# Expert stage of a transformer kernel: routed tiles scatter weighted rows to a place per choice and token; the shared phase loads them in order and POOL adds them

## The chip, the cores and the metric

One core of a Trainium2 chip. The engines are TensorE (PE, with its weight loads listed as PEld), VectorE (DVE), ScalarE (ACT), GpSimd (POOL) and SyncE (SP), which only issues DMAs. The metric is the device time of one execution in microseconds; the median of several runs is compared.

## The reference

Sixteen images of 32x32 tokens with 128 channels pass through a window attention block with an MLP (L0), a Nystrom attention (L1_attn) and an expert layer (L1_ffn). Only the last matters here:

```python
hs = gelu(einsum('td,nfd->ntf', t, sw1) + sb1[:, None, :])        # 2 shared experts, 512 hidden
shared = einsum('ntf,ndf->td', hs, sw2) + sb2.sum(axis=0)
probs = softmax(t @ gate_w.T + gate_b)                            # 8 routed experts
top_v, top_i = top_k(probs, 2)
cw = zeros_like(probs).at[arange(T)[:, None], top_i].add(top_v)
hr = gelu(einsum('td,efd->etf', t, rw1) + rb1[:, None, :])
oe = einsum('etf,edf->etd', hr, rw2) + rb2[:, None, :]
routed = einsum('etd,te->td', oe, cw)                             # only the 2 chosen have a weight
t = t + shared + routed
```

There are 16 x 1024 = 16384 tokens, each with two routed experts, so 32768 rows of routed work.

## The kernel before

The program runs in stages with a barrier between them: setup, window attention, MLP, landmarks, pinv, mix, experts. The diff touches the last two.

**Mix stage** (`phase_mix`). It works on tiles of 128 tokens, eight per image. Beside the attention output it normalises the tokens (`xn`), computes the gate, and ranks the experts (`rank`, 0 and 1 are the two chosen). DVE makes `cwl` (the weights by expert), `wts` (the two chosen weights per token) and the positions `posf`: a place in `xs_dram`, where each expert has a region of 33 tiles of 512 rows. POOL cuts each normalised token into a float16 high and low half (`xt16`) and scatters the rows of 512 bytes with 256 indirect DMAs (line 1738), 16 per image, one per choice and 128 tokens. The residual with the biases goes to `res_dram`.

**Expert stage** (`phase_experts`). Every engine runs through 540 chunks in the same order. A chunk is 128 hidden units for 512 rows: three hidden matmuls (lines 2357 to 2359), gelu on ACT into `g32` (2205), its float16 half `ghi` on ACT or DVE (2210 or 2301), the residual `glo` on DVE (2303), and twelve output matmuls (2376 to 2380). Matrix operands are split into high and low float16 halves, hence three matmuls for each product. PE's order is written out by hand: `hidden(c + 2)` stands ahead of `output(c)`, so a chunk's gelu and split have two chunks of matmuls to hide behind. First come 71 routed tiles (`NR`) of 4 chunks with 512 rows of one expert each; a small computation at the start of the stage fills a table of each tile's expert and place in `xs_dram`, and SP writes zero rows behind each expert's last row. SP loads a tile with a DMA transpose; DVE evacuates the result into `yo` one chunk into the next tile (`keep`, 2271); SP stores it to `ys_dram` in the order of tiles. In the first eight tiles DVE also works out where each token's two results lie in `ys_dram` (`packed`, 2257 to 2264).

Then come 32 shared groups of 8 chunks with 512 tokens each. DVE adds a group's result onto the residual in `acc` (`shared_sum`, 2279). POOL gathers the group's routed rows with eight indirect DMAs of 128 rows each (line 2189), each issued after one `glo`, and DVE adds them with their weights in eight operations of 128x128 spread over chunks 2 to 5 of the next group (`routed_sum`, 2290). SP loads the residuals and stores the sums.

## Time and profile before

| | |
|---|---|
| median of 3 runs | 3271.81 us (3254.0 to 3293.57) |
| span of the profiled execution | 3453.3 us |
| PE busy, share of the span | 2938.2 us, 85% |
| DVE | 2361.2 us, 68% |
| ACT | 1551.4 us, 45% |
| POOL | 1310.6 us, 38% |
| mean granted clock of PE | 0.879 of full |
| gathers (line 2189) | 256, 251.9 us on POOL |
| scatters of the mix stage (line 1738) | 256, 269.2 us on POOL |

The profiled execution is one execution under the recorder; its span, from the first to the last instruction, lies 181.5 us above the median of the runs. Busy times leave out register, semaphore and DMA-issuing instructions of SP. Times of matmuls are starts as recorded and modelled ends. In the rows of the trace, "idle before" is the time that the engine stood still ahead of an instruction, with what ended it.

### The profile page before, as it was taken

The page shows a single profiled execution, that of the slowest core. Times are in us where ns is not written, and L with a number is a line of the kernel's source. Part 1 is how long each engine was busy: PE and PEld are TensorE (multiplying, and loading weights), DVE is VectorE, ACT ScalarE, POOL GpSimd, SP SyncE. Part 2 cuts the span into 40 slices and gives each one's busy share as a digit, 9 for nine tenths or more (in the row PEclk, how much of TensorE's full clock was granted, in tenths as well). Part 3 has the DMA queues.
Part 4 walks back from the last instruction along what each step waited for, and adds up shares of the span by engine and source line. Part 5 has one row for each costly group of instructions (what it writes and reads, how often), then busy time and mean ns, then how long its engine had stood idle before and what let it go on. Part 6 is the DMA issues. An engine that isn't in the chain of part 4 may idle for free. (4 is left out here: it accounts for less than half of the span.)

```text
span 3453.3 us, 96795 instructions
## 1 busy us (share of the span) xinstructions
PE 2938.2 (85%) x35815; PEld 2159.3 (63%) x35815; DVE 2361.2 (68%) x6126; ACT 1551.4 (45%) x3112; POOL 1310.6 (38%) x1616
## 2 busy tenths in 40 slices
PE   2999999997997999988887887788829999988887
PEld 1666666665774777778855665556616666655554
DVE  3587698793555888867867676667636777666666
ACT  1475576673442333320043332323306677666665
POOL 0476576673331111100025555556550000155555
PEclk9597698796997999989998777867859999999999
DMA  3011111101221000000011111111123434322222
GB/s 114 22 40 38 38 41 39 39 29 36 71 73 43 19 24 18 18 2 4 3 30 42 45 43 35 41 39 43 43 64 84 97 95 97 85 76 79 75 78 70
DMA packets 282520, 170.58 MB, mean 49 GB/s; under 512 B 94716, under 2 KB 269192, under 8 KB 281864
## 3 DMA queue, kind: packets, MB, share of 16 engines
q1 hardware_dynamic: 265736, 131.53, 13.7%
q0 software_dynamic: 16384, 33.59, 3.2%
q8 instruction: 266, 4.36, 0.5%
q14 instruction: 134, 1.10, 0.1%
HBM read 75.13 MB, written 71.30 MB: 42 GB/s over the span
## 5 line engine op out<-in xcount | busy, mean ns | idle before, releaser
L2303 DVE TENSOR_TENSOR e_glo<-e_g,e_ghi 128x512 f16<-128x512 f32 x540 | 373.7, 692 | 251.2 <-ACT e_ghi L2210 190.8
L2205 ACT ACTIVATE e_g<-psum,b 128x512 f32<-128x512 f32 x540 | 370.2, 688 | 291.4 <-PE psum L2359 233.2
L2189 POOL DMA_INDIRECT e_got<-ys_dram,e_idx x256 | 251.9, 984 | 615.3 <-DMA ys_dram<-e_yo 423.8
L2376 PE MATMUL psum<-w2hi,e_ghi 128*128 (+1 forms) x2160 | 401.1, 221 | 72.6 <-DVE e_glo L2303 59.7
L2378 PE MATMUL psum<-w2lo,e_ghi 128*128 (+1 forms) x2160 | 395.8, 221 | 2.9 <-issue 2.9
L2380 PE MATMUL psum<-w2hi,e_glo 128*128 (+1 forms) x2160 | 396.0, 221 | 2.3 <-issue 2.3
L2376 PEld LDWEIGHTS psum<-w2hi,e_ghi 128*128 128x128 f16 x2160 | 212.8, 99 | 207.4 <-DVE e_glo L2303 89.9
L1738 POOL DMA_INDIRECT xs_dram<-m_xt,m_idxl x256 | 269.2, 1052 | 110.5 <-issue 72.5
L485 POOL TENSOR_TENSOR pT<-pT,rpbx 128x512 f32<-128x512 f32 x128 | 162.7, 1271 | 225.2 <-ACT pT L533 225.2
L2378 PEld LDWEIGHTS psum<-w2lo,e_ghi 128*128 128x128 f16 x2160 | 213.2, 99 | 36.8 <-issue 6.1
L2210 ACT ACTIVATE e_ghi<-psum,b 128x512 f16<-128x512 f32 x334 | 228.1, 683 | 0.0
L2380 PEld LDWEIGHTS psum<-w2hi,e_glo 128*128 128x128 f16 x2160 | 213.3, 99 | 4.2 <-issue 4.2
L2024 PEld LDWEIGHTS psum<-m_zd,m_p1T 128*128 128x128 f32 x1024 | 146.8, 221 | 88.0 <-issue 59.7
L2024 PE MATMUL psum<-m_zd,m_p1T 128*128 128x34 f32 x1024 | 154.0, 300 | 45.1 <-issue 31.5
L1973 PE MATMUL psum<-m_klm,m_qT 128*128 128x512 f32 x256 | 181.4, 801 | 0.0
L700 PEld LDWEIGHTS psum<-vd,pT 128*64 128x64 f32 x4096 | 159.3, 163 | 27.9 <-issue 27.6
L1754 ACT ACTIVATE m_p1T<-psum 128x512 f32<-128x512 f32 x128 | 76.4, 597 | 216.4 <-PE psum L1965 156.9
L700 PE MATMUL psum<-vd,pT 128*64 128x18 f32 x4096 | 172.6, 231 | 0.0
L601 DVE TENSOR_REDUCE mx<-psum 128x16 f16<-128x1024 f32 x128 | 155.9, 1218 | 19.5 <-PE psum L666 18.9
L1814 DVE RECIPROCAL m_r<-psum 128x8 f32<-128x8 f32 x128 | 26.2, 205 | 187.2 <-PE psum L2024 171.3
L533 ACT ACTIVATE pT<-psum 128x512 f32<-128x512 f32 x256 | 139.3, 600 | 21.2 <-PE psum L683 20.4
L1764 ACT ACTIVATE m_e<-m_e 128x512 f32<-128x512 f32 x128 | 80.9, 632 | 143.4 <-DVE m_e L1806 141.3
(329 smaller groups left out, 7663.7 us busy)
## 6 DMA issues: line engine op xcount, KB each, us to landing
ys_dram<-e_yo SPq DMA_DIRECT2D x71, 256.0 KB
xT<-in_xT SPq DMA_DIRECT2D x16, 512.0 KB, 3.8
xw<-in_x SPq DMA_DIRECT2D x16, 512.0 KB, 4.7
f_xm<-x_dram SPq DMA_DIRECT2D x32, 256.0 KB, 2.8
mid_dram<-f_xm SPq DMA_DIRECT2D x32, 256.0 KB
l_t<-mid_dram SPq DMA_DIRECT2D x16, 512.0 KB
m_t<-mid_dram SPq DMA_DIRECT2D x16, 512.0 KB
res_dram<-m_rest SPq DMA_DIRECT2D x16, 512.0 KB
```

Source lines behind the costliest of these rows:

```text
L485: gp.tensor_tensor(p, p, e, ALU.mult).then_inc(pe_ok.sem, 1)
L700: i = pe.matmul(bank(7)[half(w), 2 * (HD + 1) * h:2 * (HD + 1) * (h + 1)], pT[:, q.odd, j, w, N * g:N * g + N], vd[:, q.u, 2 * q.odd + w, ...
L1738: gp.indirect_dma_start(out=xs, out_offset=bass.IndirectOffsetOnAxis(idxl[w.odd][:, k, t:t + 1], 0), in_=xt16[w.odd][:, t].rearrange("p h ...
L1973: pe.matmul(bank(2 + q.r), qT[q.odd][:, q.t * P:(q.t + 1) * P], klm[q.odd][:].rearrange("p h l -> p (h l)"), start=True, stop=True)\
L2024: i = pe.matmul(bank(6)[:, n * h:n * h + n], p1T[:, j.r, h, :], zd[j.odd][:, h].rearrange("p a d -> p (a d)"), start=True, stop=True)
L2189: gp.indirect_dma_start(out=got[:, q % 2, k, t, :], out_offset=None, in_=ys, in_offset=bass.IndirectOffsetOnAxis(idx[:, q // 2, i:i + 1], 0))\
L2205: ac.activation(g32[:, c % 4, :], bank(c % 4), ACT.Gelu, bias=bias, scale=1.0 / WSCALE)\
L2210: ac.activation(ghi[:, c % 4, :], bank(c % 4), ACT.Gelu, bias=bias, scale=1.0 / WSCALE)\
L2303: ve.tensor_tensor(glo[:, c % 4, :], g32[:, c % 4, :], ghi[:, c % 4, :], ALU.subtract)\
L2376: pe.matmul(o, ghi[:, c % 4, g], w2hi[:, e, f, :], start=first and t == 0, stop=False, skip_group_check=True)
L2378: pe.matmul(o, ghi[:, c % 4, g], w2lo[:, e, f, :], start=False, stop=False, skip_group_check=True)
L2380: i = pe.matmul(o, glo[:, c % 4, g], w2hi[:, e, f, :], start=False, stop=True, skip_group_check=True)
```

## The change

The row that the mix stage scatters for a token grows from 512 to 576 bytes: the two float16 halves, the eight expert weights (`cwl`) and eight places (`place`, rank of the expert times 16384 plus the token). `wts` and `posA` go. In the expert stage SP loads, beside each tile's transpose, the last 64 bytes of its rows (`meta`). DVE reads the tile's expert into a register, makes the tile's row numbers (`idx`, the place or, for zero rows, a spare row of the tile), and evacuates the result with the row's weight. POOL scatters the four times 128 rows to `ys_dram`, whose first 32768 rows are now in the order of choice and token. In the shared part SP loads two blocks of 512 rows of `ys_dram` and the residual for each group, POOL adds the three, and DVE adds the group's result in one operation. The gathers, the weighted sums on DVE and the address arithmetic (`packed`) go. `LEAD`, a number of shared groups ahead of the routed tiles, is 0.

```diff
-        rconst = sb("rconst", [P, 18 + NR + 32])
+        rconst = sb("rconst", [P, 18 + NR])
...
+        xs16 = xs.bitcast(F16)
+        ys = nc.dram_tensor("ys_dram", [2 * NB * T + NR * TG, C], F32).ap()
...
+                row = [sb(f"m_row{k}", [P, NP, ROW], I32) for k in range(2)]
+                xt16 = [x[:].bitcast(F16) for x in row]
+                cwl = [x[:].bitcast(F32)[:, :, C:C + NE] for x in row]
+                place = [x[:].bitcast(F32)[:, :, C + NE:ROW] for x in row]
...
+                                    known(gp, gate, w, 16)
                                     known(gp, xtok_ok, w)
...
                                         out=xs, out_offset=bass.IndirectOffsetOnAxis(idxl[w.odd][:, k, t:t + 1], 0),
-                                        in_=xt16[w.odd][:, t].rearrange("p h c -> p (h c)"), in_offset=None)\
+                                        in_=row[w.odd][:, t], in_offset=None)\
...
-                            known(ve, cwT_ps, y - NP)
-                            ve.tensor_tensor(cwl[:], mk16[:], lg[:], ALU.mult).then_inc(gate.sem, 1)
-                            ve.tensor_tensor(wprod[:].rearrange("p k t e -> p k (t e)"),
...
-                            ve.tensor_reduce(wts[:, y.image(), :], wprod[:].rearrange("p k t e -> p (k t) e"), X, ALU.add)
+                            known(ve, xtok_ok, y)
+                            ve.tensor_tensor(cwl[y.odd], mk16[:], lg[:], ALU.mult).then_inc(gate.sem, 1)
+                            ve.scalar_tensor_tensor(out=place[y.odd], in0=rank[:], scalar=float(NB * T),
+                                                    in1=tok[:, y.image(), :].unsqueeze(2).to_broadcast([P, NP, NE]),
+                                                    op0=ALU.mult, op1=ALU.add).then_inc(gate.sem, 1)
...
+                        for s in range(NR):
                             f = sp.value_load(tab[0:1, 1, s:s + 1], min_val=0, max_val=NE * RJ)
                             if s >= 3:
...
+                                sp.wait_ge(h_ps, last_chunk[group_of["routed", s - 3]] + 1)
+                            sp.dma_start_transpose(xt[:, s % 3], xs16[bass.ds(f * TG, TG), 0:2 * C]).then_inc(xt_in[s % 3], 16)
+                            if s >= 4:
+                                sp.wait_ge(evac_ok, group_of["routed", s - 4] + 1)
+                                sp.wait_ge(idx_ok, s - 3)
+                            sp.dma_start(meta[:, s % 4], xs[bass.ds(f * TG, TG), C:ROW].rearrange("(t p) c -> p t c", p=P))\
+                                .then_inc(meta_in[s % 4], 16)
...
+                        def rest_in(i):
+                            q = finals[i]
+                            if i >= 3:
+                                sp.wait_ge(out_ok[i % 3], 16 * (i // 3))
+                            sp.dma_start(got[:, i % 3, 0], rows(ys, q)).then_inc(r_in[i % 3], 16)
+                            sp.dma_start(got[:, i % 3, 1], rows(ys, NQ + q)).then_inc(r_in[i % 3], 16)
+                            sp.dma_start(acc[:, i % 3], rows(flat, q)).then_inc(r_in[i % 3], 16)
+
                         for k in range(3):
-                            sp.wait_ge(out_ok[k], 16 * ((NQ - k + 2) // 3))
+                            sp.wait_ge(y_out[k], 64 * ((NR - k + 2) // 3))
+                        for i in range(3):
+                            rest_in(i)
...
-                                    gp.wait_ge(lo_ok, NRC + 2 * FC * q + 2 * t + k)
-                                    gp.indirect_dma_start(
-                                        out=got[:, q % 2, k, t, :], out_offset=None, in_=ys,
-                                        in_offset=bass.IndirectOffsetOnAxis(idx[:, q // 2, i:i + 1], 0))\
-                                        .then_inc(got_in[q % 2], 16)
+                                gp.indirect_dma_start(
+                                    out=ys, out_offset=bass.IndirectOffsetOnAxis(idx[:, s % 3, t:t + 1], 0),
+                                    in_=yo[:, s % 3, t, :], in_offset=None).then_inc(y_out[s % 3], 16)
+                        for i, q in enumerate(finals):
+                            gp.wait_ge(r_in[i % 3], 48 * (i // 3 + 1))
+                            a = acc[:, i % 3]
+                            gp.tensor_tensor(got[:, i % 3, 0], got[:, i % 3, 0], got[:, i % 3, 1], ALU.add).then_inc(pair_ok, 1)
+                            gp.wait_ge(pair_ok, i + 1)
+                            gp.tensor_tensor(a, a, got[:, i % 3, 0], ALU.add).then_inc(rest_ok, 1)
...
+                            ve.wait_ge(y_ps, last_chunk[n] + 1)
+                            if kind == "routed":
+                                col = ve.value_load(tab[0:1, 2, of:of + 1], min_val=0, max_val=NE - 1)
+                                ve.wait_ge(meta_in[of % 4], 16 * (of // 4 + 1))
+                                if of >= 3:
+                                    ve.wait_ge(y_out[of % 3], 64 * (of // 3))
+                                ve.tensor_tensor(idx[:, of % 3, :],
+                                                 wmeta[:, of % 4, :, bass.ds(col + NE, 1)].rearrange("p t o -> p (t o)"),
+                                                 spare[:, of, :], ALU.min).then_inc(idx_ok, 1)
+                                ve.scalar_tensor_tensor(out=yo[:, of % 3], in0=y.rearrange("p (t c) -> p t c", t=4),
+                                                        scalar=1.0 / WSCALE,
+                                                        in1=wmeta[:, of % 4, :, bass.ds(col, 1)].to_broadcast([P, 4, C]),
+                                                        op0=ALU.mult, op1=ALU.mult).then_inc(evac_ok, 1)
...
+                                ve.wait_ge(rest_ok, i + 1)
+                                a = acc[:, i % 3].rearrange("p t c -> p (t c)")
+                                ve.scalar_tensor_tensor(out=a, in0=y, scalar=1.0 / WSCALE, in1=a, op0=ALU.mult, op1=ALU.add)\
+                                    .then_inc(evac_ok, 1)
...
+                            if n >= 1 and c == first_chunk[n] + 1:
+                                evacuate(n - 1)
+                        evacuate(len(plan) - 1)
```

## Rows read from the trace of the kernel before

**Rows 1.** Busy time by stretch: PE, PEld, DVE, ACT, POOL, then PEclk, DMA

```profile
2800.00:2900.00 100.00, 98.83 (x1081) 68.41 (x1080) 72.45 (x126) 70.26 (x108) 0.00 (x0) 1.00 0.40 96
...
3100.00:3200.00 100.00, 83.86 (x866) 55.46 (x864) 66.22 (x138) 62.09 (x101) 54.75 (x57) 0.97 0.27 75
```

**Rows 2.** Order of time, the end: start, duration, instruction, idle before and releaser

```profile
3446.53 0.69 DVE L2279 SCALAR_TENSOR_TENSOR e_acc<-psum,e_acc 128x512 f32<-128x512 f32 x1 [0.94 <-PE psum L2380]
...
3450.69 0.37 SPq L2169 DMA_DIRECT2D out_dram<-e_acc  x1
```

**Rows 3.** Waits of PE, routed tiles, 2600 to 3003 us: total, times, longest

```profile
PE psum L2376 <- DVE e_glo L2303: 1.7, 4, 1.1
```

**Rows 4.** Waits of PE, shared groups, 3030 to 3440 us

```profile
PE psum L2376 <- DVE e_glo L2303: 53.3, 45, 2.1
```

**Rows 5.** DVE by line, 3015 to 3453 us: count, busy, mean ns, idle before

```profile
L2303 DVE TENSOR_TENSOR e_glo<-e_g,e_ghi 128x512 f16<-128x512 f32 x246 | 170.1, 692 | 119.8 <-ACT e_ghi L2210 72.2 <-ACT e_g L2205 22.4 <-issue 16.7
...
L2290 DVE SCALAR_TENSOR_TENSOR e_acc<-e_got,wts,e_acc 128x128 f32<-128x128 f32 x256 | 89.2, 349 | 5.0 <-DMA e_got<-ys_dram,e_idx 0.4
...
L2301 DVE CAST e_ghi<-e_g 128x512 f16<-128x512 f32 x62 | 26.9, 434 | 19.1 <-issue 10.3 <-ACT e_g L2205 8.8
...
L2279 DVE SCALAR_TENSOR_TENSOR e_acc<-psum,e_acc 128x512 f32<-128x512 f32 x32 | 21.9, 685 | 5.2 <-remote 3.6 <-PE psum L2380 1.6
```

**Rows 6.** Order of time, shared groups

```profile
3127.47 1.12 POOL L2189 DMA_INDIRECT e_got<-ys_dram,e_idx  x1 [0.31 <-issue]
...
3127.94 0.38 PE L2359 MATMUL psum<-lnT,w1lo 128*128 128x512 f16 x1
...
3129.26 0.38 PE L2359 MATMUL psum<-lnT,w1lo 128*128 128x512 f16 x1
...
3131.52 0.95 POOL L2189 DMA_INDIRECT e_got<-ys_dram,e_idx  x1 [0.30 <-issue]
...
3132.04 0.69 ACT L2205 ACTIVATE e_g<-psum,b 128x512 f32<-128x512 f32 x1 [3.00 <-PE psum L2359]
...
3134.40 0.95 POOL L2189 DMA_INDIRECT e_got<-ys_dram,e_idx  x1 [1.92 <-DVE e_glo L2303]
...
3135.30 0.38 PE L2359 MATMUL psum<-lnT,w1lo 128*128 128x512 f16 x1
```

**Rows 7.** Order of time, one routed tile

```profile
2803.72 0.69 DVE L2271 TENSOR_SCALAR e_yo<-psum 128x512 f32<-128x512 f32 x1
...
2804.78 0.69 DVE L2303 TENSOR_TENSOR e_glo<-e_g,e_ghi 128x512 f16<-128x512 f32 x1
...
2805.82 0.22 PE L2376 MATMUL psum<-w2hi,e_ghi 128*128 x1
...
2806.92 0.38 PE L2359 MATMUL psum<-e_xt,w1lo 128*128 128x512 f16 x1
...
2807.44 0.69 ACT L2205 ACTIVATE e_g<-psum,b 128x512 f32<-128x512 f32 x1
```

**Rows 8.** Waits of ACT in the mix stage, 1815 to 2577 us

```profile
ACT m_p1T L1754 <- PE psum L1965: 141.6, 55, 5.8
```

**Rows 9.** DVE by line, routed tiles, 2600 to 3010 us

```profile
L2271 DVE TENSOR_SCALAR e_yo<-psum 128x512 f32<-128x512 f32 x71 | 48.5, 683 | 0.0
...
L2264 DVE TENSOR_TENSOR e_posY<-e_posY,e_off 128x256 f32<-128x256 f32 x6 | 2.6, 426 | 0.2
```

**Rows 10.** DVE by line in the mix stage, 1815 to 2575 us

```profile
L1883 DVE TENSOR_REDUCE wts<-m_wprod 128x128 f32 (+1 forms) x15 | 4.3, 286 | 1.7 <-DVE m_wprod L1878 0.8
...
L1878 DVE TENSOR_TENSOR m_wprod<-m_sel,m_lg 128x128 f32<-128x128 f32 x15 | 4.3, 284 | 0.0
```

**Rows 11.** POOL by line, attention stage, 30 to 800 us

```profile
L485 POOL TENSOR_TENSOR pT<-pT,rpbx 128x512 f32<-128x512 f32 x126 | 160.2, 1272 | 220.6 <-ACT pT L533 220.6
```

**Rows 12.** DMA issues: queue, count, KB each, median us from issue to landing

```profile
f_xm<-x_dram SPq DMA_DIRECT2D x32, 256.0 KB, 2.8
```

**Rows 13.** POOL's scatters by line, mix stage

```profile
L1738 POOL DMA_INDIRECT xs_dram<-m_xt,m_idxl x256 | 269.2, 1052 | 110.5 <-issue 72.5 <-DVE m_idxl L1905 37.9
```

More of the change, by code:

```diff
@@ L23 @@
 F16 = mybir.dt.float16
+I32 = mybir.dt.int32
 ALU = mybir.AluOpType
@@ L48 @@
 RJ = 33
+LEAD = 0
+ROW = C + 2 * NE
 class Signal:
@@ L2054, in _, with phase_experts @@
                         tiles(pe, step)
-        def phase_experts(lnT, posA, wts):
-            NRC = NR * FC
+        def phase_experts(lnT, spare):
             NQ = 2 * NB
-            NC = NRC + NQ * 2 * FC
+            plan = [("shared", q) for q in range(LEAD)] + [("routed", s) for s in range(NR)] \
+                + [("shared", q) for q in range(LEAD, NQ)]
+            chunks = [(n, kind, of, e, f) for n, (kind, of) in enumerate(plan)
+                      for e in (range(1) if kind == "routed" else range(2)) for f in range(FC)]
+            NC = len(chunks)
+            first_chunk = [next(c for c, x in enumerate(chunks) if x[0] == n) for n in range(len(plan))]
+            last_chunk = [max(c for c, x in enumerate(chunks) if x[0] == n) for n in range(len(plan))]
+            group_of = {x: n for n, x in enumerate(plan)}
+            finals = []
+            for q in range(LEAD, NQ):
+                finals.append(q)
+                if q - LEAD < LEAD:
+                    finals.append(q - LEAD)
             with ExitStack() as c1:
@@ L2194, in _ @@
                     @block.scalar
                     def _(ac):
-                        ac.wait_ge(tab_ok, 2)
-                        for c in range(NC):
-                            e, f = place(c)
-                            if routed(c) and f == 0:
-                                own = ac.value_load(tab[0:1, 0, c // FC:c // FC + 1], min_val=0, max_val=NX - 1)
-                            bias = b1[:, own if routed(c) else e, f:f + 1]
+                        for c, (n, kind, of, e, f) in enumerate(chunks):
+                            if kind == "routed" and f == 0:
+                                if of == 0:
+                                    ac.wait_ge(tab_ok, 3)
+                                own = ac.value_load(tab[0:1, 0, of:of + 1], min_val=0, max_val=NX - 1)
+                            bias = b1[:, own if kind == "routed" else e, f:f + 1]
@@ L2295, in _ @@
+                        for c, (n, kind, of, e, f) in enumerate(chunks):
                             ve.wait_ge(g_ok, c + 1)
@@ L2335, in _ @@
                         j.then_inc(tab_ps, 1)
-                        pe.wait_ge(tab_ok, 2)
+                        pe.wait_ge(tab_ok, 3)
                         own = {}
                         def hidden(c):
-                            e, f = place(c)
+                            n, kind, of, e, f = chunks[c]
                             if c >= 4:
@@ L2361, in output @@
                         def output(c):
-                            e, f = place(c)
-                            n = group(c)
-                            first = f == 0 and e == 0
-                            if routed(c):
-                                e = own[c // FC]
-                            if first and 2 <= n:
-                                if n - 2 < NR:
-                                    pe.wait_ge(yo_ok, n - 1)
-                                else:
-                                    pe.wait_ge(sum_ok, SUMS * (n - 2 - NR) + 1)
+                            n, kind, of, e, f = chunks[c]
+                            first = c == first_chunk[n]
+                            if kind == "routed":
+                                e = own[of]
+                            if first and n >= 2:
+                                pe.wait_ge(evac_ok, n - 1)
                             pe.wait_ge(lo_ok, c + 1)
@@ L2441, in host_arrays @@
     p = np.arange(P)
+    nb = I["x"].shape[0]
     tile_of = p % 32
```

231 lines of the change are left out of this document (74 added, 157 removed).

## Prediction

> **What bounds the kernel now.** I began with the page's totals and its forty slices. TensorE (PE) is busy for 85% of a span of 3453.3 us, and the diff touches only two stages near the end, so I cut those into stretches [rows 1]. In the first of them the 71 routed tiles run: PE is busy for 99% of such a stretch, POOL does nothing. In the second, up to the last evacuation at 3446.53 us [rows 2], the 32 shared groups run: PE falls to 84%, POOL is busy for over half, and no other engine comes near full. One chunk (three hidden and twelve output matmuls) costs 100 / (1081/15) = 1.39 us in the routed part and 100 / (866/15) = 1.73 us in the shared part. The 256 shared chunks therefore cost 0.34 x 256 = 87 us more than they would at the routed pace. That is what a change here could win.
>
> The waits say who holds PE up: in the routed part output matmuls waited 1.7 us on the residual subtraction e_glo [rows 3], in the shared part 53.3 us [rows 4]. DVE itself isn't full. Per group of 8 chunks it needs 8 x 0.692 + 2 x 0.434 + 0.685 + 8 x 0.349 = 9.9 us [rows 5] of the 13.8 us that a group takes. So I followed one late subtraction back in the order of time [rows 6]. A chunk's last hidden matmul begins at 3129.26 and ends at 3129.64, and its gelu starts only at 3132.04, with ACT idle for 3.00 us before it and the profile naming PE as what it waited for: PE's result was announced 2.4 us late. Around it POOL issued four gathers back to back, from 3127.47 to 3131.52, some 0.30 us apart, and then paused for 1.92 us. In the routed part the same gelu starts 2807.44 - 2807.30 = 0.14 us after such a matmul's end [rows 7]. In the mix stage, where POOL issues 256 scatters, ACT waited 141.6 us on one kind of PE result, up to 5.8 us at a time [rows 8], which looks the same. So the trace ties this lag to POOL's indirect DMAs, gathers and scatters alike, and to nothing else of the shared part. It doesn't show a mechanism.
>
> **The change part by part.** It takes the 256 gathers out of the shared part and puts 71 x 4 = 284 scatters into the routed part, which is the full part.
>
> (a) Routed evacuation. One scaling of 683 ns [rows 9] becomes a minimum over 128x4 (the nearest row, over 128x128, takes 284 ns [rows 10]) and a scalar_tensor_tensor out of PSUM (685 ns for that shape [rows 5]). The expert number is read into a register ahead of them. No row shows such a read on DVE; its subtraction of 0.69 us runs meanwhile, so I cost the read at nothing; uncovered I put it at 0.35 us, half of that subtraction. I take 0.3 us per tile on DVE, the minimum with its gap. Behind it in DVE's order stand the cast and subtraction of the third chunk, for which PE waits next: in one tile the subtraction started at 2804.78 after the evacuation at 2803.72, ended at 2805.47, and PE used it at 2805.82 [rows 7]. Those 0.35 us cover part of it. I take 0.2 us x 71 = +14 us, from 0 (all covered) to 0.65 x 71 = +46 (read exposed). The added waits, on the row's own weights and on the scatter of three tiles before, stand in the same place; the weights are loaded four tiles ahead, the scatter has some 11 us, so they cost nothing unless POOL falls behind.
>
> (b) The address arithmetic in the first tiles goes: fifteen operations of at most 0.43 us, 6 us of DVE [rows 9], mostly covered: -2 us, from -6 to 0.
>
> (c) The routed sums in the shared part go: 256 x 0.349 = 89 us of DVE [rows 5], eight per group. They matter only where DVE is late: with two of them a chunk takes DVE 0.692 + 0.70 = 1.39 us, and one such chunk has a cast too (1.82 us), against PE's 1.32 us between equal matmuls (3127.94 to 3129.26 [rows 6]). The excess adds up to some 0.8 us per group, of which 0.35 to 0.45 us are covered: 0.4 x 32 = -12 us, from -20 to 0.
>
> (d) The lag. Of the 87 us, 75 are left for the gathers: 0.29 us each. 284 scatters at that price cost 82 us in the routed part: net +7 us. Bounds: -75 if scatters cost PE nothing there; upward, over one run of four gathers without a pause three chunks took 3135.30 - 3129.26 = 6.04 us in place of 3 x 1.39, which is 1.87 us lost [rows 6], and a tile issues exactly such a run, so 71 x 1.87 - 75 = +58. I take the mean price, since PE's slack and the pace of issue differ little on average.
>
> (e) POOL's two additions per group take 2 x 1.27 us [rows 11] of some 11 us, alone on POOL. DVE's fast casts can meet them: +3 us, 0 to +10.
>
> (f) The tail. Now the last evacuation runs from 3446.53 to 3447.2 and the last store starts at 3450.69, behind eight sums [rows 2]; after the change the store follows that evacuation: -3 us.
>
> (g) Mix stage. Per image DVE loses operations of 284 and 286 ns and a small copy and gains one, at most of the same size [rows 10]: some -0.4 x 16 = -6 at best, and DVE is seldom what is awaited there: -2 us, up to +4, since the choice of experts now also waits for POOL to have cut the rows (issued four steps before). Two more constant loads and zero rows of 576 instead of 512 bytes: +1 us.
>
> (h) SP gets 71 small loads of 64 bytes per row and loses 71 stores; both are issued ahead of need. The first shared evacuation waits for the last scatters, three loads and two additions: by my estimate 2.8 us to the evacuation (two chunks), 5.4 for the scatters, 2.8 each for their landing and the loads (the median of a 256 KB load elsewhere [rows 12]) and 2.5 for the additions, 16.3 us in all, against the 12.5 us of nine chunks and some 2 us of DVE's work before it is due. The gathers that it replaces have a like wait, so I put 0.
>
> The sum is 14 - 2 - 12 + 7 + 3 - 3 - 2 + 1 = +6 us on the 3453.3 us of the profiled execution. That execution lies 181.5 us above the median of 3271.81 us, so the recording, or this execution, holds something that timed runs don't; the lag may be part of it. If timed runs have no lag, (d) is 0 on both sides and the sum is -1. Either way no change that can be measured: 3278 us.
>
> On the recording, the Trainium skill (NOTIFIC — the notification-queue block, 7.1) says that the block that takes down an execution's events can stall the engines that report them. No run here shows whether that is this lag.
>
> **The rivals.** *Slower: four scatters in a row.* A tile issues its scatters without the pauses that a subtraction per gather gives now. If the 1.87 us of (d) hold for every tile and in timed runs, the sum is 14 - 2 - 12 + 58 + 3 - 3 - 2 + 1 = +57: 3329 us. For it: delays come in the back-to-back stretch. Against: most of it may be the recording's. It decides once a tile loses over about 1.5 us ((33 + 1 + 75)/71). Chance 0.24.
>
> *Faster: scatters are harmless beside routed work.* ACT has less to do per routed tile and recovers sooner; the shared part gets its 75 us: 14 - 2 - 12 - 75 + 3 - 3 - 2 + 1 = -76, 3196 us. Against it stands the mix stage's wait. Chance 0.17.
>
> *POOL becomes the bound.* Back to back a scatter takes 0.95 + 0.30 us if it is like a gather [rows 6], on the mean 1.052 + 0.30 [rows 13]; four make 5.0 to 5.4 us against a tile of 5.56 us. If each of a tile's two casts of 0.43 us [rows 5] holds one up, it is 5.9 to 6.3 us: 71 x 0.45 = +32, in which (a) is hidden: 3271.8 + 6 - 14 + 32 = 3296 us. Chance 0.12. The Trainium skill (SBUF — State Buffer, Who interferes with whom) has such a rule: a fast-mode copy on VectorE shuts GpSimd out from writing its DMA descriptors until it ends; the scatters' mean of 1.052 us, above the 0.95 of an undisturbed gather, would agree.
>
> **How the numbers follow.** Forecast 0.45, rivals 0.24, 0.17 and 0.12, and 0.02 for anything else. 1% (33 us) is about what a measurement of this kernel can tell from no change; its three runs span 40 us. Faster by over 1% is most of the second rival and a little of the forecast's own spread: 0.19. Slower by over 1% is most of the first rival, a third of the POOL case and some of (a)'s upper bound: 0.33. The rest, 0.48, is no change. The range from 3215 to 3338 takes in the forecast, the POOL case and the first rival's centre, and leaves out its far side and most of the faster case.
>
> **What would show it.** The routed stretches would fall below 98% PE with output matmuls waiting on e_glo, while the shared ones rise to 97% or more and 1.35 to 1.4 us per chunk; gelu starts after hidden matmuls would lag in the routed part and not in the shared part. POOL's scatters should stand 4 per tile with idle time between tiles; none there means that POOL is the bound. A routed part that keeps 1.39 us per chunk means that (d) is wrong on the fast side; tiles over 7.2 us, on the slow side.

## The result, and the profile after

The changed kernel takes 3309.35 us (median of 20 runs, 3258.26 to 3354.8), the kernel before 3278.42 us beside it (20 runs): a ratio of 1.0114, interval 1.0072 to 1.0156. The medians differ by 30.9 us; the ratio compares only the faster runs of each kernel, and says some 37 us slower, inside the predicted range and just past the 1% that the prediction called measurable.

The trace of the changed kernel tells another story at first sight. Its span is 3264.8 us, 188.5 us *shorter* than the traced execution of before. Windows of 100 us, with the columns of [rows 1], from the routed and the shared part:

```profile
2600.00:2700.00 100.00, 95.16 (x1008) 64.08 (x1006) 72.36 (x136) 65.11 (x101) 69.17 (x67) 1.00 0.49 96
3100.00:3200.00 100.00, 97.60 (x1085) 68.00 (x1083) 70.30 (x100) 81.30 (x128) 27.34 (x18) 1.00 0.33 97
```

The routed part fell from 99% PE to 95%, or from 1.39 to 100 / (1008/15) = 1.49 us a chunk. The shared part rose from 84% to 98%, to 100 / (1085/15) = 1.38 us a chunk. POOL is busy in the routed part now. These are the signs that the prediction gave for its forecast (below 98% in the routed part, 97% or more and 1.35 to 1.4 us a chunk in the shared part), and by these two traces the shared part wins far more than the routed part loses.

The start of the first gelu, of the first shared chunk's gelu and of the last chunk's gelu cut the stage into its parts (start, duration, instruction, idle before):

```profile
2471.66 0.69 ACT L2212 ACTIVATE e_g<-psum,b 128x512 f32<-128x512 f32 x1
...
2893.90 0.69 ACT L2212 ACTIVATE e_g<-psum,b 128x512 f32<-128x512 f32 x1 [0.53 <-PE psum L2328]
...
3258.51 0.69 ACT L2212 ACTIVATE e_g<-psum,b 128x512 f32<-128x512 f32 x1
```

Routed part 2893.90 - 2471.66 = 422.2 us (5.95 us a tile), shared part 364.6 us, tail to the end of the span 6.3 us: 793.1 us in all. In the trace of before the same cuts are:

```profile
2597.65 0.69 ACT L2205 ACTIVATE e_g<-psum,b 128x512 f32<-128x512 f32 x1
...
2995.09 0.69 ACT L2205 ACTIVATE e_g<-psum,b 128x512 f32<-128x512 f32 x1 [0.53 <-PE psum L2359]
...
3443.48 0.70 ACT L2205 ACTIVATE e_g<-psum,b 128x512 f32<-128x512 f32 x1
```

That is 397.4, 448.4 and 9.8 us, 855.7 in all. So by these two traces the expert stage is some 62.5 us faster, and by the runs the kernel is 37 us slower.

Groups of DVE in the changed kernel's routed part (67 of the 71 tiles, 2483 to 2882 us: count, busy, mean ns, idle before), the waits of PE (2475 to 2895 us), and POOL's scatters:

```profile
L2288 DVE TENSOR_TENSOR e_glo<-e_g,e_ghi 128x512 f16<-128x512 f32 x268 | 185.9, 694 | 101.0 <-ACT e_ghi L2217 96.2
L2286 DVE CAST e_ghi<-e_g 128x512 f16<-128x512 f32 x135 | 57.1, 423 | 0.0
L2265 DVE SCALAR_TENSOR_TENSOR e_yo<-psum,e_meta 128x512 f32<-128x512 f32 x67 | 46.3, 691 | 0.3 <-issue 0.3
L2262 DVE TENSOR_TENSOR e_idx<-e_meta,spare 128x4 int32<-128x4 f32 x67 | 11.0, 164 | 11.6 <-issue 11.4
```

```profile
PE psum L2341 <- DVE e_glo L2288: 12.9, 54, 0.6
```

```profile
L2187 POOL DMA_INDIRECT ys_dram<-e_yo,e_idx x269 | 280.9, 1044 | 149.7 <-DVE e_yo L2265 81.3 <-issue 68.5
```

To [rows 3] answers the PE wait: 1.7 us became 12.9. That is less than half of what the part loses; the ends of matmuls are modelled, and where the rest shows in PE's time isn't settled. DVE stands 11.6 us ahead of the minimum, for nothing that the profile shows ("issue"). The register read stands there in its order; after_early tests it. POOL stands 81.3 us waiting for an evacuated tile, so it isn't the bound. A hidden matmul and its gelu in the order of time, amid the scatters:

```profile
2655.52 0.38 PE L2328 MATMUL psum<-e_xt,w1lo 128*128 128x512 f16 x1
```

```profile
2656.04 0.69 ACT L2212 ACTIVATE e_g<-psum,b 128x512 f32<-128x512 f32 x1 [0.86 <-PE psum L2328]
```

The gelu starts 2656.04 - 2655.90 = 0.14 us after its matmul's end, as in [rows 7]. Of the gelus in this routed part for which ACT stood idle, none starts over 0.43 us after its last hidden matmul; in the shared part of the first trace of before, 67 start over 0.5 us after it. There is no lag beside scatters.

### The profile page after: what moved, and what is told of

It is laid out like the page before. It is cut to its first block and busy times, and to the rows that moved or that the text cites. A ratio compares the mean times of both kernels' runs of the same rounds, so it can differ in the third digit from the quotient of the medians.

```text
span 3264.8 us, 97292 instructions
## 1 busy us (share of the span) xinstructions
PE 2798.0 (86%) x35815; PEld 2081.0 (64%) x35815; DVE 2334.3 (71%) x5892; ACT 1559.3 (48%) x3112; POOL 1446.7 (44%) x1709
## 5 line engine op out<-in xcount | busy, mean ns | idle before, releaser
L2288 DVE TENSOR_TENSOR e_glo<-e_g,e_ghi 128x512 f16<-128x512 f32 x540 | 411.6, 764 | 225.2 <-ACT e_ghi L2217 217.5
L2341 PE MATMUL psum<-w2hi,e_ghi 128*128 (+1 forms) x2160 | 394.0, 219 | 34.2 <-DVE e_glo L2288 31.2
L2187 POOL DMA_INDIRECT ys_dram<-e_yo,e_idx x284 | 296.0, 1042 | 156.4 <-DVE e_yo L2265 84.3
L1744 POOL DMA_INDIRECT xs_dram<-m_row,m_idxl x256 | 266.8, 1042 | 110.6 <-issue 74.6
L2026 PE MATMUL psum<-m_zd,m_p1T 128*128 128x34 f32 x1024 | 144.7, 290 | 22.9 <-ACT m_p1T L1760 22.7
L1975 PE MATMUL psum<-m_klm,m_qT 128*128 128x512 f32 x256 | 163.4, 727 | 0.0
L704 PEld LDWEIGHTS psum<-vd,pT 128*64 128x64 f32 x4096 | 138.3, 145 | 23.5 <-issue 23.4
L2193 POOL TENSOR_TENSOR e_got<-e_got 128x512 f32<-128x512 f32 x32 | 44.7, 1396 | 241.2 <-DMA e_acc<-res_dram 241.1
L704 PE MATMUL psum<-vd,pT 128*64 128x18 f32 x4096 | 151.2, 218 | 0.0
L992 PEld LDWEIGHTS psum<-f2T,f_gl 128*128 128x128 f32 x1024 | 131.5, 191 | 20.8 <-issue 7.0
```

What stands on the lines that cost most here:

```text
L704: i = pe.matmul(bank(7)[half(w), 2 * (HD + 1) * h:2 * (HD + 1) * (h + 1)], pT[:, q.odd, j, w, N * g:N * g + N], vd[:, q.u, 2 * q.odd + w, ...
L1744: gp.indirect_dma_start(out=xs, out_offset=bass.IndirectOffsetOnAxis(idxl[w.odd][:, k, t:t + 1], 0), in_=row[w.odd][:, t], in_offset=None)\
L1975: pe.matmul(bank(2 + q.r), qT[q.odd][:, q.t * P:(q.t + 1) * P], klm[q.odd][:].rearrange("p h l -> p (h l)"), start=True, stop=True)\
L2026: i = pe.matmul(bank(6)[:, n * h:n * h + n], p1T[:, j.r, h, :], zd[j.odd][:, h].rearrange("p a d -> p (a d)"), start=True, stop=True)
L2187: gp.indirect_dma_start(out=ys, out_offset=bass.IndirectOffsetOnAxis(idx[:, s % 3, t:t + 1], 0), in_=yo[:, s % 3, t, :], in_offset=None).t ...
L2288: ve.tensor_tensor(glo[:, c % 4, :], g32[:, c % 4, :], ghi[:, c % 4, :], ALU.subtract)\
```

## The experiments

The expert stage's parts in every trace, cut as above (us; the tail goes to the end of the span). Of the shared part the second group stands by itself, from the gelu of its first chunk to that of the third group: in it the first group's sums have to wait for what the routed tiles left in `ys_dram`, and it is called the join below.

| kernel | first gelu | routed | shared | of it the second group | tail | expert stage |
|---|---|---|---|---|---|---|
| before, first trace | 2597.65 | 397.4 | 448.4 | 20.96 | 9.8 | 855.7 |
| before_again | 2501.95 | 395.8 | 348.8 | 16.04 | 9.6 | 754.2 |
| before_burst | 2501.96 | 396.2 | 348.9 | 15.89 | 9.9 | 755.0 |
| before_loads | 2523.05 | 396.0 | 340.0 | 10.66 | 9.4 | 745.3 |
| the changed kernel | 2471.66 | 422.2 | 364.6 | 18.65 | 6.3 | 793.1 |
| after_store | 2554.27 | 421.9 | 361.5 | 14.32 | 6.3 | 789.7 |
| after_early | 2460.94 | 406.0 | 363.5 | 18.96 | 6.3 | 775.8 |
| after_early2 | 2481.84 | 403.3 | 362.9 | 19.81 | 6.3 | 772.5 |
| early2_store | 2522.57 | 398.9 | 357.3 | 13.18 | 6.3 | 762.6 |
| after_noadd | 2521.75 | 422.0 | 339.8 | 13.56 | 6.3 | 768.1 |
| after_dve | 2529.19 | 404.6 | 342.4 | 14.41 | 7.9 | 754.9 |

One part repeats to under 1 us where the code in it is the same (routed 395.8, 396.2, 396.0; or 422.2, 421.9, 422.0), while whole runs of one kernel spread over 100 us and more. The mean granted clock of these parts is 0.99 to 1.00 in every trace, but for the shared part of the first one (0.97). The verdicts below rest on the parts, of one trace each.

**before_again: a second trace of the unchanged kernel**

The edit is none.

> The kernel before, unchanged, recorded a second time. The two traces differ by 855.7 - 793.1 = 62.5 us in favour of the changed kernel in the expert stage, yet the runs say 1.1% slower. Theory A: the first recorded execution of before was unlike its timed runs; the gathers delay PE little there. Then a second trace shows shared groups near 11 us in place of 14.1 us, a shared part near 355 us and a span below 3330 us. Theory B: the gathers' delay is in every execution, and the changed kernel loses some 95 us outside the expert stage. Then the shared groups take 14 us again and the stages before the experts are some 100 us shorter than in the trace of the changed kernel.

3258.19 us, span 3256.1 us. The cuts of its expert stage, and the windows:

```profile
2501.95 0.69 ACT L2205 ACTIVATE e_g<-psum,b 128x512 f32<-128x512 f32 x1
...
2897.75 0.69 ACT L2205 ACTIVATE e_g<-psum,b 128x512 f32<-128x512 f32 x1 [0.53 <-PE psum L2359]
...
3246.51 0.69 ACT L2205 ACTIVATE e_g<-psum,b 128x512 f32<-128x512 f32 x1
```

```profile
3100.00:3200.00 100.00, 99.30 (x1116) 70.42 (x1114) 86.58 (x178) 82.87 (x130) 75.09 (x75) 1.00 0.36 100
```

Theory A. The shared part takes 348.8 us in place of 448.4, 1.34 us a chunk, with 99.3% PE and all the gathers still there. Set against this trace, the change costs 793.1 - 754.2 = 38.9 us in the expert stage, which is what the runs say (37 us). ACT's waits for a hidden matmul, in this trace and then in the first one of before (total, times, longest):

```profile
ACT e_g L2205 <- PE psum L2359: 42.7, 84, 0.6
```

```profile
ACT e_g L2205 <- PE psum L2359: 111.1, 114, 3.0
```

No wait is over 0.6 us, where the first trace had 3.0. The delay of [rows 6] is not in this execution. The mix stage gives the prediction's other support away. The wait of [rows 8] is still there, as long as ever, and the order of time shows what it is:

```profile
ACT m_p1T L1754 <- PE psum L1965: 158.8, 81, 5.7
```

```profile
1905.34 1.11 PE L1965 MATMUL psum<-ident,m_e 128*128 128x128 f32 x4 [2.23 <-ACT m_e L1764]
...
1906.49 0.60 ACT L1754 ACTIVATE m_p1T<-psum 128x512 f32<-128x512 f32 x1 [1.21 <-PE psum L1965]
```

PE's transposes start at 1905.34 after 2.23 us of waiting for ACT, end at 1906.45, and ACT goes on at 1906.49. The wait is for work that PE could not start sooner; nothing is announced late.

**before_burst: gathers without pauses**

```diff
+                            gp.wait_ge(lo_ok, NRC + 2 * FC * q)
                             for t in range(4):
                                 for k in range(2):
                                     i = k * NP + 4 * (q % 2) + t
-                                    gp.wait_ge(lo_ok, NRC + 2 * FC * q + 2 * t + k)
```

> The kernel before, with the eight gathers of a shared group issued in one run after its first subtraction, without the wait for a further subtraction ahead of each. The first trace of before showed PE's results up to 2.4 us late in runs of four gathers; the second trace showed none of it and groups of 10.8 us. Theory (the delay belonged to that one execution): groups of 10.7 to 10.9 us. Rival (unpaced runs of indirect DMAs delay PE): a run of eight loses at least the 1.87 us of a run of four, groups of 12.6 us or more.

3258.76 us. The shared part takes 348.9 us, as before_again's 348.8:

```profile
3101.00:3201.00 100.00, 99.21 (x1111) 69.97 (x1108) 86.72 (x178) 82.61 (x130) 75.53 (x75) 1.00 0.35 98
```

Runs of eight gathers back to back delay PE by nothing that can be seen. The prediction's first rival loses its mechanism, since the changed kernel's scatters show no lag either.

**before_loads: no gathers**

```diff
+                        def got_rows(q):
+                            for r in range(2):
+                                sp.dma_start(got[:, q % 2, r], ys[(r * NQ + q) * TG:(r * NQ + q) * TG + TG, :]
+                                             .rearrange("(t p) c -> p t c", p=P)).then_inc(got_in[q % 2], 16)
...
-                                    gp.indirect_dma_start(
-                                        out=got[:, q % 2, k, t, :], out_offset=None, in_=ys,
-                                        in_offset=bass.IndirectOffsetOnAxis(idx[:, q // 2, i:i + 1], 0))\
-                                        .then_inc(got_in[q % 2], 16)
```

> Before, with the eight gathers of a shared group replaced by two ordered loads of 512 rows each on SP, so that POOL does nothing in the shared part; the weighted sums on DVE stay. It leaves out the routing of the results: the loaded rows belong to other tokens. Theory B (gathers cost PE 0.29 us each): 75 us faster than before, ratio 0.977. Theory A: within 10 us of before, ratio 0.997 to 1.003; shared groups of 11 us.

3267.77 us (10 runs) against 3279.16, ratio 0.9978, interval 0.9883 to 1.0073: by the runs, no difference. By the parts it is 348.8 - 340.0 = 8.8 us. The join holds 16.0 - 10.7 = 5.4 of them. There DVE waits for the first group's gathers in before_again:

```profile
DVE e_acc L2290 <- DMA e_got<-ys_dram,e_idx: 3.6, 1, 3.6
```

Theory A: the gathers cost 8.8 us, not 75. In the other groups it is 3.4 us, and DVE's casts took 496 ns there in before_again and 420 here.

**after_store: no scatters**

```diff
+                            sp.dma_start(ys[s * TG:s * TG + TG, :].rearrange("(t p) c -> p t c", p=P), yo[:, s % 3])\
+                                .then_inc(y_out[s % 3], 16)
...
-                                gp.indirect_dma_start(
-                                    out=ys, out_offset=bass.IndirectOffsetOnAxis(idx[:, s % 3, t:t + 1], 0),
-                                    in_=yo[:, s % 3, t, :], in_offset=None).then_inc(y_out[s % 3], 16)
```

> The changed kernel with the 284 scatters replaced by 71 ordered stores of 512 rows on SP; minimum, weighted evacuation and everything else stay. It leaves out the order of choice and token in the stored rows. If scatters cost PE nothing in the routed part (the trace: gelu 0.14 us after its matmul, as without them), it takes the time of the changed kernel, less some 5 us for the last scatters at the join: 3300 to 3310 us, ratio to before 1.008 to 1.012. If they delay PE at the gathers' price of 0.29 us each, it is 82 us faster: ratio 0.986.

Its four runs lie from 3297.56 to 3371.82 us; the median of 3350.06 lies outside the 3300 to 3310 expected, but they spread too wide to say anything: in the traced one, 3343.9 us long, the stages ahead of the experts, which the edit doesn't touch, took 2554.27 us where the changed kernel took 2471.66. The parts decide: routed 421.9 against 422.2 us. The scatters cost the routed tiles of the changed kernel nothing; the evacuation or the second load is left for the 26 us that they lose. The shared part is 3.1 us shorter; the join, which no longer waits for the last scatters, is 4.3 us shorter.

**after_early: the register read moved**

```diff
-                                col = ve.value_load(tab[0:1, 2, of:of + 1], min_val=0, max_val=NE - 1)
...
                         for c, (n, kind, of, e, f) in enumerate(chunks):
+                            late = n >= 1 and c == first_chunk[n] + 1
+                            if late and plan[n - 1][0] == "routed":
+                                s = plan[n - 1][1]
+                                col = ve.value_load(tab[0:1, 2, s:s + 1], min_val=0, max_val=NE - 1)
                             ve.wait_ge(g_ok, c + 1)
```

> The changed kernel with the register read of a tile's expert moved ahead of the waits of the chunk in which the tile is evacuated, so that it runs while DVE waits. In the trace of the changed kernel DVE stands 0.15 to 0.5 us ahead of the minimum, and a tile takes 5.93 us in place of 5.56 us. Theory: two thirds of the 0.37 us are this read: a tile of 5.7 us, 16 us faster than the changed kernel, ratio to before 1.006. Rival: DVE's two instructions (0.73 us in place of 0.61 us) or contention with POOL cost the 0.37 us: no gain, ratio 1.011.

Four runs, 3238.51 to 3356.3 us, median 3295.46. The routed part takes 406.0 us: 16.3 us less, the 16 us expected. DVE no longer stands ahead of the minimum:

```profile
L2261 DVE TENSOR_TENSOR e_idx<-e_meta,spare 128x4 int32<-128x4 f32 x67 | 10.5, 156 | 0.0
```

The read was the largest part of the loss.

**after_early2: the minimum moved too.** The edit is shown against after_early; the same lines go from the evacuation:

```diff
                                 col = ve.value_load(tab[0:1, 2, s:s + 1], min_val=0, max_val=NE - 1)
+                                ve.wait_ge(meta_in[s % 4], 16 * (s // 4 + 1))
+                                if s >= 3:
+                                    ve.wait_ge(y_out[s % 3], 64 * (s // 3))
+                                ve.tensor_tensor(idx[:, s % 3, :],
+                                                 wmeta[:, s % 4, :, bass.ds(col + NE, 1)].rearrange("p t o -> p (t o)"),
+                                                 spare[:, s, :], ALU.min).then_inc(idx_ok, 1)
                             ve.wait_ge(g_ok, c + 1)
```

> The changed kernel with the register read and the minimum of the routed evacuation both moved ahead of the waits of the chunk in which the tile is evacuated, where DVE stands about 1 us; only the weighted evacuation itself stays behind the subtraction. Theory: DVE's extra time between two subtractions is all that a routed tile loses, so with 0.04 us of it left (0.69 us against 0.68 us an instruction) a tile takes 5.56 to 5.6 us, as in before (5.56 us), and the routed part 396 to 399 us against 422 us. Rival: part of the loss is POOL's scatters or the second load: a tile stays at 5.65 us or more.

403.3 us, 5.68 us a tile: a miss. Only 2.6 us more went with the minimum, and 7.5 us over before's 395.8 (5.57 us a tile) stay. DVE's casts and POOL's scatters show why (count, busy, mean ns, idle before):

```profile
L2289 DVE CAST e_ghi<-e_g 128x512 f16<-128x512 f32 x133 | 65.5, 493 | 0.0
L2258 DVE SCALAR_TENSOR_TENSOR e_yo<-psum,e_meta 128x512 f32<-128x512 f32 x67 | 45.8, 683 | 0.0
```

```profile
L2187 POOL DMA_INDIRECT ys_dram<-e_yo,e_idx x267 | 291.8, 1093 | 118.3 <-issue 89.0 <-DVE e_yo L2258 29.3
```

In the changed kernel a cast took 423 ns and a scatter 1044 ns, and POOL paused 81.3 us for evacuated tiles. Now a cast takes 493 ns, a scatter 1093 ns, and the pause is 29.3 us: with tiles closer together, casts fall on scatters. In after_early they took 467 ns already. Of the 142 casts of this routed part, the 79 that overlap a scatter in part took 549 ns on the mean; the others, those that lie wholly within a scatter too, took 420. That is 2 x 0.07 = 0.14 us per tile, if it is all on the path.

**early2_store: the same without scatters.** The edit joins those of after_early2 and after_store:

```diff
+                            sp.dma_start(ys[s * TG:s * TG + TG, :].rearrange("(t p) c -> p t c", p=P), yo[:, s % 3])\
...
-                                gp.indirect_dma_start(
...
+                                col = ve.value_load(tab[0:1, 2, s:s + 1], min_val=0, max_val=NE - 1)
```

> The changed kernel with the read and the minimum moved ahead, and the 284 scatters replaced by 71 ordered stores on SP, so that POOL does nothing beside the routed tiles. It leaves out the order of choice and token in the stored rows. With the scatters a routed tile still takes 5.68 us, DVE's casts take 493 ns in place of 419 ns and a scatter 1093 ns in place of 1043 ns. Theory: the scatters lengthen the casts, which stand between two subtractions, and this is what is left of the loss: casts of 419 ns and tiles of 5.55 to 5.57 us. Rival: the second load of each tile, or the instruction that weights while it evacuates, costs it: tiles of 5.65 us or more.

```profile
L2292 DVE CAST e_ghi<-e_g 128x512 f16<-128x512 f32 x133 | 55.6, 418 | 0.0
...
L2283 DVE TENSOR_TENSOR e_idx<-e_meta,spare 128x4 int32<-128x4 f32 x67 | 10.9, 163 | 34.2 <-issue 33.5
```

Casts (first row) are back at 418 ns, and the routed part takes 398.9 us, 5.62 us a tile where before_again took 5.57 on the same count: between the theory (no loss left) and the rival (5.65 or more). The scatters' share is 4.4 us of the 7.5; the other 3.1 us are not explained by casts. DVE stands 34.2 us ahead of the minimum here, so its waits, now ahead of a subtraction, may be it; the second load of each tile may be it too. Neither was tried. Without scatters the read and the minimum together are worth 421.9 - 398.9 = 23.0 us, with them 18.9.

**after_noadd: no additions on POOL**

```diff
-                            gp.tensor_tensor(got[:, i % 3, 0], got[:, i % 3, 0], got[:, i % 3, 1], ALU.add).then_inc(pair_ok, 1)
-                            gp.wait_ge(pair_ok, i + 1)
-                            gp.tensor_tensor(a, a, got[:, i % 3, 0], ALU.add).then_inc(rest_ok, 1)
+                            gp.tensor_copy(got[:, i % 3, 0, 0, 0:1], got[:, i % 3, 1, 0, 0:1]).then_inc(rest_ok, 1)
```

> The changed kernel with POOL's two additions per shared group replaced by a copy of one column; the loads stay. It leaves out the sum of the routed rows. A shared group of the changed kernel takes 11.2 us (median) against 10.8 us of before, though DVE has 2.8 us less to do. Theory: POOL's additions slow DVE (e_glo took 845 ns on the mean, 689 ns where POOL was idle): without them a group takes 10.56 to 10.65 us and e_glo 690 ns. Rival: the three loads per group and their traffic cost it: groups stay above 11 us. The wait at the join (second group 18.65 us) should shrink by the 2.5 us of the additions and no more.

Shared part 339.8 us against 364.6, groups of 10.54 us (median), e_glo 692 ns: the theory, with groups just under the range. DVE in the shared groups, of the changed kernel and then of this one:

```profile
L2288 DVE TENSOR_TENSOR e_glo<-e_g,e_ghi 128x512 f16<-128x512 f32 x231 | 194.1, 843 | 91.8 <-ACT e_ghi L2217 89.5
...
L2276 DVE SCALAR_TENSOR_TENSOR e_acc<-psum,e_acc 128x512 f32<-128x512 f32 x29 | 19.6, 677 | 0.0
```

```profile
L2286 DVE TENSOR_TENSOR e_glo<-e_g,e_ghi 128x512 f16<-128x512 f32 x232 | 160.6, 692 | 106.0 <-ACT e_ghi L2215 103.3
...
L2274 DVE SCALAR_TENSOR_TENSOR e_acc<-psum,e_acc 128x512 f32<-128x512 f32 x29 | 19.8, 682 | 0.0
```

At the join DVE's wait for POOL fell from 5.77 us (below) to 3.33, by the 2.4 us expected:

```profile
2961.72 0.69 DVE L2274 SCALAR_TENSOR_TENSOR e_acc<-psum,e_acc 128x512 f32<-128x512 f32 x1 [3.33 <-POOL e_got L2193]
```

The join itself fell by twice that, from 18.65 to 13.56 us, a miss (its two ends in the changed kernel, then here):

```profile
2905.10 0.69 ACT L2212 ACTIVATE e_g<-psum,b 128x512 f32<-128x512 f32 x1 [0.63 <-PE psum L2328]
2923.75 0.69 ACT L2212 ACTIVATE e_g<-psum,b 128x512 f32<-128x512 f32 x1 [0.63 <-PE psum L2328]
```

```profile
2954.99 0.69 ACT L2210 ACTIVATE e_g<-psum,b 128x512 f32<-128x512 f32 x1 [0.63 <-PE psum L2326]
2968.55 0.69 ACT L2210 ACTIVATE e_g<-psum,b 128x512 f32<-128x512 f32 x1 [0.63 <-PE psum L2326]
```

So 5.1 us of the 24.8 are the join's, and 19.7 lie in the other groups, 0.64 us each. More than the wait goes because POOL, once the first loads have landed, adds for the next two groups as well, from 2914.28 to 2920.29 us, and DVE is slow beside it:

```profile
2916.02 1.48 DVE L2286 CAST e_ghi<-e_g 128x512 f16<-128x512 f32 x1
2917.54 3.91 DVE L2288 TENSOR_TENSOR e_glo<-e_g,e_ghi 128x512 f16<-128x512 f32 x3
```

The additions cost 24.8 us: a group's eight subtractions take 843 ns on the mean in place of 692, 1.2 us per group, though nothing about them differs. By overlap, the 178 subtractions that met no addition in the changed kernel's shared part took 691 ns on the mean, the 79 that did some 1180. A stretch with POOL, in the changed kernel, shows it (the third row is three subtractions in a row, 3.92 us for some 1.9):

```profile
2946.24 0.69 DVE L2288 TENSOR_TENSOR e_glo<-e_g,e_ghi 128x512 f16<-128x512 f32 x1 [0.62 <-ACT e_ghi L2217]
2946.88 0.43 DVE L2286 CAST e_ghi<-e_g 128x512 f16<-128x512 f32 x1
2947.34 3.92 DVE L2288 TENSOR_TENSOR e_glo<-e_g,e_ghi 128x512 f16<-128x512 f32 x3
```

```profile
2947.10 1.33 POOL L2193 TENSOR_TENSOR e_got<-e_got 128x512 f32<-128x512 f32 x1 [9.67 <-DMA e_acc<-res_dram]
2948.51 1.60 POOL L2195 TENSOR_TENSOR e_acc<-e_acc,e_got 128x512 f32<-128x512 f32 x1
```

The evacuation, with one operand in PSUM, takes 677 ns in the changed kernel and 682 without the additions; the 15 of 32 that lie wholly within an addition took 678. The Trainium skill (SBUF — State Buffer, Who interferes with whom) says that a VectorE instruction with two SBUF inputs contends with a GpSimd instruction that reads SBUF. These rows agree: the subtraction has two such inputs, the evacuation one. Scatters touch the subtraction little: 694 ns on the mean in the routed part of the changed kernel, 701 in after_early, where the 63 that lie wholly within a scatter took 733, up to 769.

**after_dve: the best of both, with the sums on DVE**

```diff
+                        def add(i, k):
+                            if k == 0:
+                                ve.wait_ge(r_in[i % 3], 32 * (i // 3 + 1))
...
+                            ve.tensor_tensor(a, a, got[:, i % 3, k], ALU.add).then_inc(sum_ok, 1)
...
-                                ve.wait_ge(rest_ok, i + 1)
+                                ve.wait_ge(a_in[i % 3], 16 * (i // 3 + 1))
...
+                            if n > NR and 2 <= c - first_chunk[n] < 4:
+                                add(n - 1 - NR, c - first_chunk[n] - 2)
```

> The changed kernel with the read and the minimum moved as in the run beside it, and with the shared sums made by DVE: the evacuation adds onto the residual, loaded before the last scatters land, and two additions of 128x512 follow one and two chunks later; POOL does nothing in the shared part. Theory: POOL's additions and the wait at the join are the rest of the loss. Routed part 397 us, shared part 340 to 346 us, tail 8 us: an expert stage of 745 to 752 us against 754 us in the second trace of before and 793 us in the changed kernel; ratio to before 0.996 to 1.000. Rival: DVE's additions (some 0.65 us each) make PE wait as much as POOL's did: groups above 11 us, ratio 1.003.

3253.79 us (12 runs) against 3294.18 (17 runs), ratio 0.9974, interval 0.9923 to 1.0024. The shared part is 342.4 us, as expected, with groups of 10.61 us; the routed part, 404.6, is not the 397 expected, with the loss that after_early2 left. The expert stage takes 754.9 us, over the 745 to 752 expected, against before's 754.2.

```profile
2700.00:2800.00 100.00, 98.46 (x1057) 67.16 (x1056) 76.06 (x141) 68.90 (x106) 77.47 (x70) 1.00 0.48 101
3100.00:3200.00 100.00, 100.00 (x1134) 71.81 (x1132) 76.11 (x125) 84.53 (x133) 0.00 (x0) 1.00 0.33 96
```

```profile
L2300 DVE TENSOR_TENSOR e_glo<-e_g,e_ghi 128x512 f16<-128x512 f32 x232 | 160.4, 691 | 76.6 <-ACT e_ghi L2217 73.9
L2259 DVE TENSOR_TENSOR e_acc<-e_acc,e_got 128x512 f32<-128x512 f32 x58 | 39.7, 684 | 0.0
```

PE is full in this stretch of the shared part, and DVE's subtractions take 691 ns beside its own additions. The change's loss is mended and nothing is won: before's shared part was within 9 us of what it takes with POOL idle, so there was little to win. No version here beats the kernel before by more than the runs can tell.

## Why the prediction came out as it did

The range held and the sum had the right sign, but the likeliest case, no measurable change, was off by 31 us. That the range held is luck: its upper end of 3338 us was there for the lag and for POOL as the bound, and neither came about; the loss came from two terms that the prediction had put at +14 and +3. One of its steps was wrong in kind, three were mis-sized.

**"So the trace ties this lag to POOL's indirect DMAs" failed.** The lag belonged to the one execution whose trace I read. Neither before_again nor before_burst shows it, with the same gathers or denser ones. Its excess wasn't uniform: of the 197.2 us over the span of before_again, 95.7 lie ahead of the first gelu of the expert stage (where the mean granted clock was 0.85, against 0.89), 99.6 in the shared part, and 1.6 in the routed part. What made that execution so isn't settled. All the timed runs of before lie from 3225 to 3373 us, so none was as long; two of them at a like mean clock (0.875 and 0.880) have spans of 3345.6 and 3370.6 us. Whether recording it had a part in that is not shown either: before_again and before_burst were recorded too, without the lag. The mix stage's wait, which "looks the same", was a plain dependence, and its place in the order of time would have told so.

**(d) therefore had little content.** The gathers cost 3.4 us outside the join (before_loads), 284 scatters 0.3 us beside routed tiles (after_store): some -3 us. The sum carried +7 for it and the bounds -75 and +58. The remark that in timed runs (d) may be 0 on both sides was nearly the true case.

**(a) was right in mechanism and too small:** +14 was 26.4 us. The read, costed at nothing because the subtraction would cover it, is 16.3 us of that, 0.23 us a tile, under my price of 0.35 for an uncovered one. It was hardly covered: the minimum needs the register, and DVE stood 11.6 / 67 = 0.17 us ahead of it on the mean with nothing else to do. The minimum adds 2.6 us. The bound of 46 held.

Scatters blur that split: once the read is gone they lengthen casts, and cost 4.4 us in place of 0.3. Without scatters the read and the minimum are 23.0 us (early2_store against after_store). So the 26.4 us are these 23.0, 0.3 of scatters, and 3.1 that stay open.

**(e) was mis-sized:** +3, 0 to +10, was 19.7 us outside the join, beyond its bound. Only the casts were thought to meet the additions; the subtractions do too, and there are eight of them in a group. POOL's two additions suffer as well: 1.40 and 1.57 us on the mean, not the 1.27 each of the prediction.

**(c) was mis-sized too:** -12 was some -3. Outside the join, before_loads, with the weighted sums but no POOL, takes 340.0 - 10.7 = 329.3 us, and after_noadd, with neither sums nor additions, 339.8 - 13.6 = 326.2. The sums cost 3.1 us and hid otherwise; this compares two kernels that differ in more than the sums. **(b)** was -2, and before_again's first ten tiles take 0.4 us more than ten later ones. **(f)** was -3 and is 6.3 - 9.6 = -3.3. **(g)** the traces can't tell from 0 within the spread of the mix stage. **(h)** was 0 and is +2.6, the join's 18.65 us against 16.04 in before_again. The first shared evacuation waits for POOL (DVE, then POOL, of the changed kernel):

```profile
2914.28 0.69 DVE L2276 SCALAR_TENSOR_TENSOR e_acc<-psum,e_acc 128x512 f32<-128x512 f32 x1 [5.77 <-POOL e_acc L2195]
...
2911.58 1.26 POOL L2193 TENSOR_TENSOR e_got<-e_got 128x512 f32<-128x512 f32 x1 [7.03 <-DMA e_acc<-res_dram]
```

DVE stands 5.77 us, and behind it in its order the subtractions for which PE waits. In before_again it stood 3.60 us for the first gathers.

**The sum from the traces**: routed 422.2 - 395.8 = +26.4, shared 364.6 - 348.8 = +15.8 (join +2.6; in the other groups additions +19.7, gathers -3.4, sums -3.1), tail -3.3: +38.9 us, against 37 in the runs. Of the rivals, "scatters are harmless" was right about scatters and wrong about the gain, since there was no gain to have; "four scatters in a row" had no mechanism; "POOL becomes the bound" did not come about in the changed kernel (POOL paused 81.3 us), and shows in part, as casts lengthened by scatters, once the read is out of the way.

## What to carry to other kernels

Before a stretch's slowness is put to a cause, see whether a second execution has it: a trace whose span lies 5% above the median of the runs, and above every one of them, may show what the timed runs don't have, and its difference from another trace is no result. Price a register read wherever the next instruction on that engine uses it (here 0.23 us a tile), and try it ahead of a wait that is there anyway. Work that is moved to an idle engine isn't free where it slows the busy one: here POOL's 3.0 us of additions per group lengthened DVE's subtractions by 1.2 us and the group by 0.64, where the weighted sums on DVE had cost some 0.1.

## What the runs showed of the hardware

- POOL's additions of 128x512 lengthened DVE's subtractions (two operands in SBUF) from 692 to 843 ns on the mean; POOL's scatters touched these little (694 to 701 ns) and lengthened casts instead, from 419 to 493 ns on the mean of after_early2 (549 for those that overlap a scatter in part).
- The first stage, with the same code, ran at either level of PE's clock. Windows of after_store (span 3343.9 us) and of the changed kernel (columns as in [rows 1]):

```profile
100.00:200.00 100.00, 97.37 (x1580) 70.17 (x1580) 60.38 (x138) 48.39 (x131) 49.18 (x80) 0.54 0.10 32
200.00:300.00 100.00, 89.90 (x2304) 66.58 (x2301) 89.79 (x205) 71.02 (x194) 74.73 (x122) 1.00 0.13 38
300.00:400.00 100.00, 95.98 (x1597) 68.99 (x1596) 61.44 (x141) 49.86 (x134) 52.48 (x86) 0.56 0.11 33
```

```profile
200.00:300.00 100.00, 89.44 (x2264) 65.89 (x2262) 88.71 (x199) 69.44 (x190) 72.61 (x121) 1.00 0.12 38
300.00:400.00 100.00, 89.67 (x2298) 66.28 (x2299) 89.59 (x203) 70.55 (x192) 74.37 (x121) 1.00 0.15 48
```

At a granted clock of 1.00 (2.4 GHz) PE got through some 2300 matmuls in 100 us, at 0.54 to 0.56 (little over the lower level, 1.2 GHz) through some 1600. Ahead of the fall at 300 us PE had been busy for 90% of the window, and so it had in the changed kernel, where the clock stayed up. The first gelu of the expert stage lies between 2461 and 2554 us in these traces, the first one of before apart, while a part of the stage repeats to under 1 us. The spread of whole runs goes with the granted clock: of the 17 runs of before beside after_dve, the eight at a mean of 0.911 or more took 3227 to 3311 us, the nine at 0.895 or less 3287 to 3373. One run of before_loads took 4043.19 us, at a mean of 0.629.
